# Cross attention with both query tiles in one product of 256 columns and scores in tiles of 32 rows

### Which function is being tuned?

```python
q = split_heads(query @ w_q.T + b_q)      # query: layer norm of x, 256 rows
k = split_heads(key @ w_k.T + b_k)        # key = value = the context, 64 rows
v = split_heads(value @ w_v.T + b_v)
scores = jnp.einsum('bhqd,bhkd->bhqk', q, k) / scale
attn = jax.nn.softmax(scores, axis=-1)
ctx = jnp.einsum('bhqk,bhkd->bhqd', attn, v)
out = ctx @ w_o.T + b_o
...
x = x + _L0_xattn_ref(_layernorm(x, axis=-1), ctx_1024, ctx_1024, ...)
...
x = x + _L1_xattn_ref(_layernorm(x, axis=-1), ctx_1024, ctx_1024, ...)
```

### What does the change do?

- The score products take both query tiles at once (256 columns), and only the 32 rows of qT and `kall` that are not zero for the two heads. Those of one quadrant j (rows 32j to 32j + 31) go to bank 4 + j, and the four quadrants take turns in the order.
- Maxima are written by VectorE at places 32j + i, so that the transpose, now of 128 columns, puts the four heads of a quadrant in its rows; `negmax` is filled with zeros by GpSimd once. `headsel` has 128 rows of 4 x 64 instead of 16 of 16 x 64, copied from four new columns `headrow` of the weights.
- TensorE does all scores, then both transposes, then waits for both copies of maxima, then all subtractions; then sums and values of each bank in turn, also in products of 256 columns, into one bank for denominators and one for values.
- ScalarE copies both maxima first and then takes four exponentials, each of two heads' pairs over 256 queries.
- VectorE waits for denominators and values of both tiles together, and does reciprocal and product one tile after the other.

```diff
@@ -135,7 +135,7 @@
 
 
         ctx2 = sb("ctx2", [128, 2, C])
-        headsel = sb("headsel", [16, H, C], BF16)
+        headsel = sb("headsel", [128, 4, C], BF16)
         kT = {L: sb(f"kT_{L}", [128, C]) for L in ("x0", "x1")}
         kT2 = sb("kT2", [128, C])
         kall = {L: sb(f"kall_{L}", [128, H, C]) for L in ("x0", "x1")}
...
@@ -146,8 +146,8 @@
         qrot = sb("qrot", [128, 2, T, H, 8])
         brot = sb("brot", [128, 2, T, H, 8])
         qrow = sb("qrow", [128, T, D])
-        negmax = sb("negmax", [128, T, H], BF16)
-        negmaxT = sb("negmaxT", [16, S], BF16)
+        negmax = sb("negmax", [128, T, 128], BF16)
+        negmaxT = sb("negmaxT", [128, S], BF16)
         rden = sb("rden", [128, S])
         onT = sb("onT", [128, S])
 
...
@@ -361,7 +362,7 @@
         YB = (5, 4)
         OUT = (0, 3)
         WEIGHTS = 4
-        MAXB, DENB, OB = (0, 2), (0, 2), (1, 3)
+        MAXB, DENB, OB = (0, 2), 1, 3
         BUSY = 2
         LATE_S = 10
         SELF_K, SELF_Q = {"s0": 6, "s1": 4}, (3, 5, 6)
...
@@ -463,6 +464,7 @@
                 pool.memset(onehot[:, k, k:k + 1], 1.0).then_inc(onehot_ready, 1)
             for L in CR:
                 pool.memset(vx[L][:, :, :], 0.0).then_inc(vx_blank, 1)
+            pool.memset(negmax[:, :, :].rearrange("p t c -> p (t c)").bitcast(F32), 0.0).then_inc(negmax_blank, 1)
             pool.wait_ge(early_loaded, 16)
 
             pool.tensor_scalar(centre[:, :], col("ident"), -1.0 / D, None, ALU.add).then_inc(centre_ready, 1)
...
@@ -581,19 +583,16 @@
 
                 def maxima(t):
                     act.wait_ge(maxT_filled.sem, maxT_filled.at(L, t + 1))
-                    act.copy(negmaxT[:, 128 * t:128 * t + 128], bankb(MAXB[t])[0:16, 0:128]).then_inc(maxT_ready.sem, 1)
-
-                def probabilities(t, half):
-                    n = 2 * t + half
+                    act.copy(negmaxT[:, 128 * t:128 * t + 128], bankb(MAXB[t])[:, 0:128]).then_inc(maxT_ready.sem, 1)
+
+                def probabilities(n):
                     act.wait_ge(s_filled.sem, s_filled.at(L, n + 1))
                     act.activation(cross_p(n), bank(4 + n), ACT.Exp, scale=CROSS_SCALE).then_inc(p_ready.sem, 1)
 
-                maxima(0)
-                probabilities(0, 0)
-                maxima(1)
-                probabilities(0, 1)
-                probabilities(1, 0)
-                probabilities(1, 1)
+                for t in range(T):
+                    maxima(t)
+                for n in range(4):
+                    probabilities(n)
 
             def queries_by_row(L, g, n):
                 b, at = query_place(g)
...
@@ -825,7 +824,8 @@
                 dve.tensor_tensor_scan(hist[:, n, :], decay[:, n:n + 1].broadcast_to([128, S]),
                                        bank(n // 2 % 4)[:, n % 2 * S:n % 2 * S + S], 0.0, ALU.mult, ALU.add).then_inc(scanned, 1)
             dve.tensor_copy(identb[:, :], col("ident")).then_inc(identb_ready, 1)
-            dve.tensor_copy(headsel[:, :, :], col("ident")[0:16, 0:16].unsqueeze(2).broadcast_to([16, H, C])).then_inc(headsel_ready, 1)
+            dve.wait_ge(mid_loaded, 16)
+            dve.tensor_copy(headsel[:, :, :], col("headrow").unsqueeze(2).broadcast_to([128, 4, C])).then_inc(headsel_ready, 1)
 
             dve.wait_ge(gated_ready, 1)
             dve.wait_ge(rows_loaded, 16)
...
@@ -852,20 +852,21 @@
                             ps = bank(QB)[:, (2 * t + n) * D:(2 * t + n + 1) * D].rearrange("p (h d) -> p h d", d=8)
                             dve.scalar_tensor_tensor(qrot[:, n, t], ps, rstd[:, 0, t:t + 1], by_position(col(table))[:, t], ALU.mult, ALU.mult
                                                      ).then_inc(qrow_ready.sem, 1)
+                dve.wait_ge(negmax_blank, 1)
                 for t in range(T):
                     dve.wait_ge(a_filled.sem, a_filled.at(L, t + 1))
-                    dve.tensor_reduce(negmax[:, t, :], psum[:, 2 * t:2 * t + 2, :].rearrange("p b (h c) -> p (b h) c", c=C), AX.X, ALU.max,
+                    dve.tensor_reduce(negmax[:, t, :].rearrange("p (j w) -> p j w", w=32)[:, :, 0:4],
+                                      psum[:, 2 * t:2 * t + 2, :].rearrange("p b (j i c) -> p (b j) i c", i=4, c=C), AX.X, ALU.max,
                                       negate=True).then_inc(max_ready.sem, 1)
 
-                for t in range(T):
-                    dve.wait_ge(den_filled.sem, den_filled.at(L, t + 1))
+                dve.wait_ge(den_filled.sem, den_filled.at(L, 1))
+                for t in range(T):
                     of = slice(128 * t, 128 * t + 128)
-                    mark(dve.reciprocal(rden[:, of], bank(DENB[t])[:, 0:128]))
-                for t in range(T):
-                    of = slice(128 * t, 128 * t + 128)
-                    dve.wait_ge(dve_step, done[0] - T + 1 + t)
-                    dve.wait_ge(o_filled.sem, o_filled.at(L, t + 1))
-                    dve.tensor_tensor(onT[:, of], bank(OB[t])[:, 0:128], rden[:, of], ALU.mult).then_inc(o_ready.sem, 1)
+                    mark(dve.reciprocal(rden[:, of], bank(DENB)[:, of]))
+                    settle()
+                    if t == 0:
+                        dve.wait_ge(o_filled.sem, o_filled.at(L, 1))
+                    dve.tensor_tensor(onT[:, of], bank(OB)[:, of], rden[:, of], ALU.mult).then_inc(o_ready.sem, 1)
                 add_result(L)
 
             def attention(L):
...
@@ -1163,42 +1164,38 @@
                     ins.then_inc(a_filled.sem, 1)
 
 
-                def scores(t, g):
-                    pe.matmul(bank(4 + 2 * t + g // 4)[:, g % 4 * 128:g % 4 * 128 + 128], flat(kall[L])[:, g * 128:g * 128 + 128],
-                              qT[:, t * 128:t * 128 + 128], start=(g % 4 == 0), stop=False, skip_group_check=True)
+                def scores(g):
+                    of = slice(32 * (g // 2), 32 * (g // 2) + 32)
+                    pe.matmul(bank(4 + g // 2)[:, g % 2 * S:g % 2 * S + S], flat(kall[L])[of, g * 128:g * 128 + 128],
+                              qT[of, :], start=(g % 2 == 0), stop=False, skip_group_check=True)
 
                 def maxima(t):
                     pe.wait_ge(max_ready.sem, max_ready.at(L, t + 1))
-                    pe.transpose(bankb(MAXB[t])[0:16, 0:128], negmax[:, t, :], identb[:, :]).then_inc(maxT_filled.sem, 1)
-
-                def less_maxima(t, half):
-                    pe.wait_ge(maxT_ready.sem, maxT_ready.at(L, t + 1))
-                    for g in range(4 * half, 4 * half + 4):
-                        ins = pe.matmul(bank(4 + 2 * t + half)[:, g % 4 * 128:g % 4 * 128 + 128],
-                                        headsel[:, :, :].rearrange("p h c -> p (h c)")[:, g * 128:g * 128 + 128], negmaxT[:, t * 128:t * 128 + 128],
+                    pe.transpose(bankb(MAXB[t])[:, 0:128], negmax[:, t, :], identb[:, :]).then_inc(maxT_filled.sem, 1)
+
+                def less_maxima(j):
+                    of = slice(32 * j, 32 * j + 32)
+                    for i in range(2):
+                        ins = pe.matmul(bank(4 + j)[:, i * S:i * S + S],
+                                        headsel[of, :, :].rearrange("p h c -> p (h c)")[:, i * 128:i * 128 + 128], negmaxT[of, :],
                                         start=False, stop=True, skip_group_check=True)
                     ins.then_inc(s_filled.sem, 1)
 
-                def sums(t, half):
-
-                    n = 2 * t + half
-                    pe.wait_ge(p_ready.sem, p_ready.at(L, n + 1))
-                    of = slice(32 * half, 32 * half + 32)
-                    for c in range(4):
-                        ins = pe.matmul(bank(DENB[t])[32 * c:32 * c + 32, 0:128], col("denpat")[:, of], cross_p(n)[:, 128 * c:128 * c + 128],
+                def sums(j):
+                    pe.wait_ge(p_ready.sem, p_ready.at(L, j + 1))
+                    for i in range(2):
+                        half, c = divmod(2 * j + i, 4)
+                        ins = pe.matmul(bank(DENB)[32 * c:32 * c + 32, 0:S], col("denpat")[:, 32 * half:32 * half + 32], cross_p(j)[:, i * S:i * S + S],
                                         start=(half == 0), stop=(half == 1), skip_group_check=True)
-                    if half:
+                    if j == 3:
                         ins.then_inc(den_filled.sem, 1)
 
-                def values(t, half):
-
-                    n = 2 * t + half
-                    pe.wait_ge(p_ready.sem, p_ready.at(L, n + 1))
-                    of = slice(32 * half, 32 * half + 32)
-                    for c in range(4):
-                        ins = pe.matmul(bank(OB[t])[32 * c:32 * c + 32, 0:128], vx[L][:, c, of], cross_p(n)[:, 128 * c:128 * c + 128],
+                def values(j):
+                    for i in range(2):
+                        half, c = divmod(2 * j + i, 4)
+                        ins = pe.matmul(bank(OB)[32 * c:32 * c + 32, 0:S], vx[L][:, c, 32 * half:32 * half + 32], cross_p(j)[:, i * S:i * S + S],
```

(51 more changed lines are left out.)

### Where does the old version spend its time?

One profiled execution on the slowest core, in us unless ns is written; L12 is line 12 of the kernel. 1 busy time (PEld: TensorE's weight loads), 2 busy tenths in 40 slices (PEclk: granted clock), 3 DMA queues, 4 the chain that ended last, 5 costly groups with the idle time before them and its releaser, 6 DMA issues.

```text
span 132.4 us, 2340 instructions; the slowest of 8 cores (127.7 to 132.4 us)
## 1 busy us (share of the span) xinstructions
PE 116.8 (88%) x885; PEld 72.4 (55%) x885; DVE 76.0 (57%) x210; ACT 66.2 (50%) x157; POOL 34.7 (26%) x62
## 2 busy tenths in 40 slices
PE   6499999989997679799999999767999979998893
PEld 2166624545783342245479999533345447777382
DVE  0365599756227769893324934788995353706601
ACT  3068201432431549988837558269688521346070
POOL 7673790029500970000009320110000004000400
PEclk9999999999999968999999999999999999999999
DMA  4899994000000000000000000000000000000001
GB/s 61 236 232 295 310 315 163 0 7 0 2 0 5 0 2 0 0 0 5 0 0 0 0 5 0 0 2 0 0 5 0 0 0 5 0 0 5 0 0 40
DMA packets 2155, 5.62 MB, mean 42 GB/s; under 512 B 480, under 2 KB 1120, under 8 KB 1888
## 3 DMA queue, kind: packets, MB, share of 16 engines
q1 hardware_dynamic: 2144, 5.47, 14.6%
HBM read 5.34 MB, written 0.13 MB: 41 GB/s over the span
## 4 chain that ended last, share of the span: by engine, by line
PE 58%; issue 13%; DVE 12%; ACT 8%; DMA 4%; POOL 2%; POOLq 1%; SPq 0%; DVEq 0%; ACTq 0%
PE psum L1333 7%; PE psum L1320 6%; PE psum L1431 5%; PE psum L1443 5%; DMA early<-weights_early 4%; PE psum L1103 4%; PE psum L1167 3%; PE psum L1282 3%; ACT kz_s L603 3%; PE psum L1093 2%; DVE qs_s L926 2%; POOL rstd L418 2%; PE psum L1481 2%; PE psum L1078 2%; PE psum L1488 1%
## 5 line engine op out<-in xcount | busy, mean ns | idle before, releaser
L418 POOL TENSOR_TENSOR rstd<-veps,minus_half 128x2 f32<-128x2 f32 x5 | 3.5, 710 | 61.5 <-DVE veps L745 61.5
L657 ACT ACTIVATE P<-psum 128x512 f32<-128x512 f32 x32 | 17.6, 602 | 3.4 <-PE psum L1320 3.0
L1040 PE MATMUL psum<-busy 128*128 128x512 bf16 (+1 forms) x55 | 15.3, 391 | 1.3 <-POOL busy L452 1.3
L932 DVE TENSOR_REDUCE qs_s<-psum 128x4 bf16<-128x1024 f32 x12 | 14.4, 1225 | 0.7 <-PE psum L1282 0.6
L1282 PE MATMUL psum<-kz_s,QA_s 128*128 128x512 bf16 x32 | 10.6, 407 | 1.2 <-ACT QA_s L600 0.5
L825 DVE TENSOR_TENSOR_SCAN hist<-decay,psum 128x256 f32<-128x256 f32 x16 | 9.6, 666 | 3.3 <-PE psum L1078 2.0
L1320 PE MATMUL psum<-QM_s,kz_s 128*128 128x256 bf16 (+1 forms) x64 | 10.7, 274 | 0.7 <-ACT QM_s L662 0.4
L1167 PE MATMUL psum<-qT,kall_x 128*128 128x128 f32 x64 | 10.1, 291 | 0.0
L1333 PE MATMUL psum<-P,vp_s 128*32 128x256 f32 x128 | 9.4, 388 | 0.0
L1040 PEld LDWEIGHTS psum<-busy 128*128 128x128 bf16 x55 | 5.8, 114 | 6.4 <-issue 2.9
L863 DVE RECIPROCAL rden<-psum 128x128 f32<-128x128 f32 x4 | 3.5, 926 | 9.8 <-PE psum L1188 9.8
(11 more groups left out here) (252 smaller groups left out, 219.0 us busy)
## 6 DMA issues: line engine op xcount, KB each, us to landing
w<-expert_w SPq DMA_DIRECT2D x2, 1024.0 KB, 15.1
late<-weights_late SPq DMA_DIRECT2D x1, 872.5 KB, 12.2
rows<-bias_rows SPq DMA_DIRECT2D x1, 712.0 KB, 9.0
fw<-mlp_w SPq DMA_DIRECT2D x2, 256.0 KB, 16.0
mid<-weights_mid SPq DMA_DIRECT2D x1, 424.5 KB, 7.0
early<-weights_early SPq DMA_DIRECT2D x1, 387.0 KB, 5.3
x<-tokens SPq DMA_DIRECT2D x1, 128.0 KB, 2.4
result<-yout SPq DMA_DIRECT2D x2, 64.0 KB, 1.6
```

What stands on the lines that cost most here:

```text
L418: pool.tensor_tensor(rstd[:, int(L == "s1"), :], veps[:, :], minus_half[:, 0, :], ALU.pow).then_inc(rstd_ready.sem, 1)
L657: act.activation(P[:, h:h + 2, kc, :], bank(at).rearrange("p (h s) -> p h s", h=2), ACT.Exp, scale=A["scale"]).then_inc(p_ready.sem, 1)
L932: dve.tensor_reduce(qs[L][:, h:h + QH, 0], psum[:, 2 * t:2 * t + 2, :].rearrange("p b (h c) -> p (b h) c", c=S), AX.X, ALU.max, negate=Tru ...
L1040: pe.matmul(bank(to)[:, 0:width], busy[:, 0:128], busy[:, 0:width], start=True, stop=True)
```

### What were the times without the change?

| | |
|---|---|
| median of 3 runs | 134.38 us (133.59 to 136.73) |
| span of the profiled execution, slowest core | 132.4 us |
| spans of the 8 cores | 127.7 to 132.4 us |
| busy PE / DVE / ACT / POOL | 116.8 / 76.0 / 66.2 / 34.7 us |
| chain that ended last, by engine | PE 58%, issue 13%, DVE 12%, ACT 8% |
| mean granted TensorE clock of this core | 0.987 |

### What was predicted before the run?

The chain was taken to follow TensorE until the last exponential, then VectorE's reciprocals. Exponentials ending 1.6 us earlier, partly given back, left 0.7 us per layer, 1.4 us in two: 132.9 us, between 131.3 and 135.0.

### Faster or slower?

Slower: a run takes 0.63% more time than it did.

The changed kernel takes 135.24 us (median of 20 runs, 134.10 to 138.64) against 134.75 us before (20 runs, 133.05 to 137.43). Some executions of either kernel are lengthened by a slower state of one die or both; over the others the ratio is 1.0063, with a 95% interval of 1.0033 to 1.0092. That is 0.6% slower, where 132.9 us, 1.1% faster than 134.38 us, was forecast. Run once more beside the other experiments it gave 1.0083 (1.0047 to 1.0118).

What follows compares the result with a forecast made beforehand.

Steps and rivals of the forecast that it cites:

- Row tiles overlap, so the scores get short: Both cross attentions: quadrants overlap at about 0.07 us a pass, as column tiles do, so all scores are done near 33.1 us.
- The second maxima, then transpose, copy, subtraction and four exponentials set the end: First cross attention: from second maxima at 34.03 us, this chain ends the last exponential at 37.3 us, 1.6 us earlier.
- Part is given back by sums that come together and reciprocals one after the other: Behind the last exponential: denominators 0.65 us later, reciprocals 1.77 us, products 0.42 us; onT near 40.4 instead of 41.02 us.
- The shorter copy of headsel and the new memset lie beside the path: The shorter headsel copy and the added memset are off the critical path and count as zero.
- TensorE's thinner work: Second, smaller risk: less TensorE work costs it its clock; no size and no chance of its own given.
- row tiles that don't overlap: Both cross attentions: scores end near 36.1 us, each layer 1.4 us later, kernel about 137 us; slower by over 2%: 0.10.

### Why was the prediction wrong: the stages gained what was forecast, and the clock took it back?

**Row tiles overlap, so the scores get short: right.** The prediction had all 16 score passes done in about 1 us if the four quadrants of 32 rows overlap. They took 1.15 us in the changed kernel and 3.62 us when the same products were made over all 128 rows.

**The second maxima, then transpose, copy, subtraction and four exponentials set the end: right.** It put the last exponential 5.6 us after VectorE's start on the maxima of a cross attention; measured 5.6 us (first cross attention, at full clock), against 7.2 us before.

**Part is given back by sums that come together and reciprocals one after the other: right, and of the right size.** Denominators were forecast 0.65 us behind the last exponential, the first reciprocal started 0.72 us behind it; onT, the normalized result that is projected, was forecast 8.7 us after the start of the maxima and was whole after 8.8. A cross attention was to gain 0.7 us: at full clock the first went from 11.36 to 10.70 us and the second from 11.26 to 10.52 us.

**The shorter copy of headsel and the new memset lie beside the path: nothing shows otherwise.** The copy went from 0.67 to 0.29 us, while VectorE waited for TensorE behind it in both kernels (0.68 us, then 1.08 us).

**TensorE's thinner work was a small risk without a price: this step failed.** The forecast named that risk and left it out of its sum: minus 1.4 us takes the clock of before for granted. It cost more than was gained. TensorE had been idle for 0.4 to 0.7 us in the second cross attention and is now idle for 3.3 to 3.6 us (cores at full clock), in gaps of at most 0.95 us: it waits for the second maxima, for their copy, for the first exponential and for both reciprocals, since its scores are all done at the start. In the kernel before no core's granted clock fell there; in the changed kernel it fell to 0.5, the 1.2 GHz level, in six of eight cores, in each of two profiled executions. The Trainium skill (TensorE: Matmul & The Clock Gate, Part 1, What's actually happening) has the clock throttled by default and released by activity, and the trace agrees in kind.

In a core where it falls twice the second cross attention takes about 11.9 us instead of 10.5, mostly because the products for denominators and values run at half clock (the first reciprocal starts 2.03 us behind the last exponential, not 0.72), and the last stage 9.4 us instead of 8.4, because a block of products that only keep TensorE busy takes 4.22 us and not 2.54, and the transposes stand behind it. These 2.4 us exceed the 1.4 us won in both cross attentions. Behind the first cross attention the clock was at 0.5 for 6.4 and 8.1 us on average, against 3.4 us before, and the stretch from it up to the second one took 70.05 and 70.55 us (medians) against 69.63.

**The main cause is the clock that falls in TensorE's new gaps, and filling them shows it.** With products that nothing reads in TensorE's idle stretches of both cross attentions, and nothing else changed, the kernel takes 0.9876 of the kernel before (0.9810 to 0.9942), where the changed kernel takes 1.0063 (1.0033 to 1.0092). From the first cross attention's first maxima to the end of the program, a core then takes 99.2 us (median), against 100.7 before and 101.7 and 101.8 in the two profiles of the changed kernel. So the gain was there, forecast as 1.4 us, and 1.5 us came out once the clock held. With the filler in the second cross attention alone none of eight cores fell there; with it in the first alone three of eight still did. Over all profiles of the changed kernel the clock fell there in 15 of 24 cores without filler and in 0 of 16 with it. Times with the filler in one half were too scattered to split the loss between the halves. The same filler in the kernel before was not run; with it the second cross attention takes 10.52 us, as on the cores of the changed kernel whose clock held without it, so the filler is not what made the stage short.

**The rival named in the prediction, row tiles that don't overlap, is refuted.** It would have given 12.8 us in a cross attention. Made to happen, by the same products over 128 rows, it took 12.06 and 11.89 us; the 16 passes took 3.62 us and not the 4.0 of the forecast, which is about half of the difference in the first of them. That kernel took 1.0317 of the time before, of which the stages account for 1.6 us of 4.

**When the clock first rises goes far to decide which core is the slowest; the forecast had no term for it.** The time is that of the slowest core, and the first maxima started anywhere from 27 to 34 us. In the profiles of all kernels here, on 63 of 64 cores (one has no record of the clock there), that start follows the moment at which TensorE last came to full clock ahead of it: 5 to 13 us gives 27.1 to 29.8 us, 18 to 21 us gives 30.6 to 32.5 us, and 25.6 to 26.5 us gives 33.5 to 34.4 us. The slowest core in the first profile of the changed kernel was one of the last kind: it won 1.5 us behind its first maxima and lost 2.7 us ahead of them. Its clock fell once in the second cross attention, for 0.9 us, and not at all behind the first. So that core alone shows little of the main cause. It shows in the medians of the cores (101.7 us against 100.7 from the first maxima on), in a core that began at 31.5 us and ended at 133.1 us where the slowest before ended at 132.4, and in the ratios.

**What stays open.** Which pattern of gaps makes the clock fall: scores from bfloat16 copies in the old order left TensorE idle for 1.3 to 1.6 us in the second cross attention, with two of eight cores falling, and products over 128 rows left 2.6 to 2.9 us, with none. What makes the clock rise late on some cores at the start, and whether it did in all executions of the kernel with products over 128 rows: in the profiled one the late start is 2.5 of its 4 us.

### What carries over to other kernels?

When a change takes work from TensorE and not from the engines that it waits for, the freed time becomes gaps, and gaps can cost its clock, for the useful products and for any filler queued behind them: price that case as a term of the sum, from rows at the lower clock. Compare the granted clock of every core, and stretches that begin at the same work in both kernels, since the slowest core may be slowest for what it did before the changed stage. If the stages gained and the whole didn't, put filler into the new gaps, in a bank that is free there and short enough to end before the awaited semaphore comes: here it turned 0.6% slower into 1.2% faster.

### What did the runs show of the hardware?

- Four tiles of 32 rows in turn, each quadrant to its own bank, made 16 float32 passes of 256 columns in 1.15 us; over 128 rows the same passes took 3.62 us.
- The granted clock fell to 0.5 (1.2 GHz) on core 2 with TensorE busy for 2.17 of the 3.50 us ahead of it, in gaps of 0.84 us and less.
- Filler at the end of a stage can do harm: at half clock the block of 11 wide products ahead of the last stage took 4.22 us instead of 2.54, and the transposes behind it started 1.1 us later though their input was begun only 0.06 us later.
- At the start of the program cores come to full clock at different times, 5 to 26.5 us in, and the trace may hold no clock record before that. The products themselves show it: four of them took 1.00 us on one core where they took 0.56 us on another, and the first maxima came at 34.4 and 31.7 us.
